# A ViT block with a soft mixture of experts: token tiles loaded first, a new order of the work ahead of the first expert, and the phi scaling moved to VectorE

## What was changed

`WARM_UP` goes from 4 to 11. SyncE issues the tokenizer's weights and the first two token tiles ahead of the attention weights. All sort keys ahead of the first expert are new, on four engines. The scaling of phi leaves ScalarE (eight activations of 192 columns with a scale for each partition) and becomes two VectorE multiplications of 768 columns by a broadcast factor.

```diff
@@ -29,7 +29,7 @@
 EO_IN = 2 * 16
 LN_EPS = 1e-5
 L2_EPS2 = 1e-24
-WARM_UP = 4
+WARM_UP = 11
 PIECES = 6
 FILL = 5
 SB = S // 2
@@ -237,12 +237,12 @@
             def tokens_in(t):
                 sp.dma_start(xTs[:, t, :, :], xT[t]).then_inc(tok_in[t], 16)
 
+            sp.dma_start(eog[:, 0:PK + 1, :], wtokT).then_inc(wtok_in, 16)
+            tokens_in(0)
+            tokens_in(1)
             for part, done in ((slice(0, VC), attn_in), (slice(VC, None), vo_in)):
                 sp.dma_start(wat[:, part], wattnA[:, part]).then_inc(done, 16)
                 sp.dma_start(watC[:, part], wattnC[:, part]).then_inc(done, 16)
-            sp.dma_start(eog[:, 0:PK + 1, :], wtokT).then_inc(wtok_in, 16)
-            tokens_in(0)
-            tokens_in(1)
             tokens_in(2)
             sp.dma_start(phi_in_rows[:, :], phi).then_inc(phi_in, 16)
             tokens_in(3)
@@ -333,8 +333,8 @@
                 pool.wait_ge(rE_up, t + 1)
                 weights(dwn, 0, t, rE).then_inc(dwn_up, 1)
 
-            turns((w1_first, (19.7, 34.9,)), (w2_first, (38.1, 42.0,)), (pow1, (12.8, 15.1, 17.9, 23.1,)),
-                  (phi_pow, (18.1,)), (pow2, (25.8, 33.5, 37.5, 40.8,)), (first_dwn, (41.4, 46.3, 46.8, 50.0,)))
+            turns((pow1, (8.7, 10.8, 14.1, 21.1,)), (phi_pow, (15.2,)), (pow2, (22.5, 26.4, 30.1, 33.2,)),
+                  (first_dwn, (33.8, 37.6, 39.0, 41.0,)), (w1_first, (23.0, 41.3,)), (w2_first, (34.1, 44.2,)))
             pool.wait_ge(tE_up, 1)
 
             def body(j, first, last):
@@ -360,13 +360,6 @@
                 for c in range(4 * half, 4 * half + 4):
                     x = nc.scalar.activation(junk[:, c, :], phT[:, c, :], ACT.Square, accum_out=pss[:, c:c + 1])
                 x.then_inc(phsq_up, 1)
-
-            def phi_scale(half):
-
-                act.wait_ge(phs_up, 1)
-                for c in range(4 * half, 4 * half + 4):
-                    x = nc.scalar.activation(phT[:, c, :], phT[:, c, :], ACT.Copy, scale=phs[:, c:c + 1])
-                x.then_inc(phin_up, 1)
 
             def phi_hi(part):
 
@@ -498,14 +491,14 @@
             def gelu_table(_):
                 nc.scalar.preload_act_table(ACT.Gelu)
 
-            turns((fold_vo, (9.3,)), (phi_squares, (12.1, 15.1,)), (phi_scale, (21.5, 23.4,)),
-                  (phi_hi, (27.7, 32.1,)), (x1T, (14.5, 19.6, 25.2, 25.9,)), (keys, (17.8, 24.7, 28.9, 30.0,)),
-                  (values, (21.1, 22.8, 35.0, 36.3,)), (exps, (20.1, 26.7, 31.1, 35.3,)),
-                  (pT, (23.1, 29.7, 33.3, 37.8,)), (xnT, (30.7, 38.4, 40.2, 43.1,)),
-                  (spread, (29.5, 34.8, 38.8, 42.3,)), (near_exp, (38.1, 44.6, 45.8, 48.5,)),
-                  (far_copy, (39.1, 39.7, 42.5, 45.2, 46.4, 47.1, 50.5, 52.5,)), (far_exps, (43.5, 49.6, 53.6, 56.1,)),
-                  (expert_max, (56.3,)), (slots_hi_first, (51.2, 53.4,)), (gelu_table, (57.4,)),
-                  (lambda e: w1_split(e, e, e, 0), (18.3, 33.6,)), (lambda e: w2_split(e, e, e, 0), (36.7, 41.0,)))
+            turns((fold_vo, (15.7,)), (x1T, (12.3, 13.1, 20.3, 23.9,)), (keys, (15.4, 16.2, 23.1, 26.9,)),
+                  (values, (17.7, 23.6, 27.4, 29.8,)), (exps, (17.9, 18.8, 25.1, 29.0,)),
+                  (pT, (20.1, 23.4, 27.3, 30.2,)), (xnT, (24.7, 30.4, 33.5, 36.3,)),
+                  (spread, (23.8, 27.6, 32.6, 34.9,)), (near_exp, (30.8, 36.6, 37.2, 39.6,)),
+                  (far_exps, (39.9, 40.7, 45.1, 46.0,)), (expert_max, (46.9,)), (gelu_table, (47.3,)),
+                  (phi_squares, (13.5, 10.9,)), (phi_hi, (22.1, 26.0,)),
+                  (far_copy, (31.5, 32.2, 35.0, 36.8, 37.5, 38.1, 41.6, 42.9,)), (slots_hi_first, (42.3, 43.5,)),
+                  (lambda e: w1_split(e, e, e, 0), (16.6, 27.8,)), (lambda e: w2_split(e, e, e, 0), (20.6, 38.6,)))
 
             def body(j, first, last):
                 for u in range(2):
@@ -710,6 +703,13 @@
                 nc.vector.tensor_copy(gqk[:, 0, :], Y[:, 0, 0:D1])
                 nc.vector.tensor_copy(gqk[0:DC1, 1, :], Y[0:DC1, 1, 0:D1]).then_inc(gqk_up, 1)
 
+            def phi_scale(half):
+
+                dve.wait_ge(phs_up, 1)
+                c = slice(4 * half, 4 * half + 4)
+                nc.vector.tensor_tensor(phT[:, c, :], phT[:, c, :], phs[:, c].unsqueeze(2).broadcast_to([P, 4, D]),
+                                        ALU.mult).then_inc(phin_up, 1)
+
             def phi_sums(_):
 
                 dve.wait_ge(phsq_up, 2)
@@ -745,14 +745,14 @@
                 link(nc.vector.tensor_reduce(uS[:, :], uE[:, :, :], AX.X, ALU.add))
                 nc.vector.reciprocal(ru[:, :], uS[:, :]).then_inc(gate_up, 1)
 
-            turns((fold_qk, (7.8,)), (phi_sums, (17.8,)), (phi_lo, (29.1, 34.6,)),
-                  (stats1, (11.6, 13.9, 16.7, 21.7,)), (norm1, (13.5, 15.9, 23.1, 23.8,)),
-                  (score_max, (19.2, 26.1, 30.4, 33.5,)), (prob_sums, (21.2, 27.8, 33.4, 38.0,)),
-                  (residual, (24.5, 32.2, 36.1, 39.5,)), (norm2, (26.6, 34.2, 38.2, 41.8,)),
-                  (xnT_lo, (31.2, 39.1, 43.2, 44.4,)), (less_near_max, (37.4, 43.8, 45.1, 47.8,)),
-                  (sums, (38.6, 45.7, 46.3, 49.4,)), (far_max, (40.7, 46.7, 49.9, 53.6,)),
-                  (less_far_max, (42.2, 48.4, 50.0, 54.9,)), (token_max, (55.2,)),
-                  (slots_lo_first, (51.0, 56.0,)))
+            turns((fold_qk, (11.7,)), (phi_sums, (15.0,)), (stats1, (7.4, 9.6, 12.9, 19.8,)),
+                  (norm1, (9.3, 11.4, 17.1, 22.3,)), (score_max, (16.7, 18.2, 24.6, 28.5,)),
+                  (prob_sums, (18.7, 19.7, 26.6, 30.6,)), (residual, (21.2, 25.1, 28.9, 32.0,)),
+                  (norm2, (23.1, 27.0, 31.2, 34.4,)), (xnT_lo, (26.2, 30.9, 34.1, 36.8,)),
+                  (less_near_max, (30.1, 35.7, 36.2, 38.9,)), (sums, (31.5, 37.1, 38.5, 40.4,)),
+                  (far_max, (33.1, 37.5, 40.8, 43.7,)), (token_max, (45.9,)), (phi_lo, (23.4, 27.3,)),
+                  (slots_lo_first, (42.9, 46.4,)), (less_far_max, (34.7, 39.4, 41.9, 44.9,)),
+                  (phi_scale, (17.4, 18.8,)))
             dve.wait_ge(far_exp, NT)
 
             def body(j, first, last):
@@ -967,13 +967,12 @@
                         if t == NT - 1:
                             x.then_inc(sl_mm, 1)
 
-            turns((tok, (9.3, 11.6, 14.4, 19.5,)), (fold_qk, (5.6,)), (fold_vo, (7.8,)),
-                  (t1, (14.0, 19.1, 24.4, 24.9,)), (keys, (16.6, 22.8, 27.0, 28.4,)),
-                  (vv, (17.7, 21.6, 33.2, 34.1,)), (scores, (18.4, 25.4, 29.6, 32.6,)),
-                  (pT, (22.4, 28.1, 32.2, 37.2,)), (attend, (23.8, 31.5, 35.5, 38.8,)),
-                  (t2, (30.2, 35.1, 39.3, 42.6,)), (phi_T, (26.0, 30.5,)),
-                  (logits, (36.1, 37.6, 39.6, 40.9, 43.8, 45.1, 46.3, 49.1,)),
-                  (slots_first, (47.6, 47.6, 47.6, 50.6,)), (keep_busy, (50.7,)))
+            turns((tok, (5.2, 7.2, 10.7, 17.6,)), (fold_qk, (9.2,)), (fold_vo, (12.9,)),
+                  (t1, (10.5, 12.7, 19.5, 22.8,)), (keys, (14.2, 15.1, 22.0, 25.7,)), (vv, (16.5, 19.9, 23.1, 26.8,)),
+                  (scores, (16.0, 17.1, 23.7, 27.4,)), (pT, (19.7, 21.8, 26.6, 29.9,)),
+                  (attend, (20.5, 24.4, 27.9, 31.3,)), (t2, (24.2, 28.3, 33.0, 35.8,)),
+                  (slots_first, (38.7, 39.2, 40.9, 41.4,)), (phi_T, (20.9, 24.9,)),
+                  (logits, (28.6, 30.1, 31.7, 33.2, 34.6, 36.0, 37.2, 39.7,)), (keep_busy, (42.3,)))
 
             def f1_pair(a, j, u):
```

## The computation

```python
h = patches @ W.T + b                       # tokenizer, 768 -> 192
h = h + attention(layernorm(h))             # q, k, v, o of 192x192, softmax over the 64 tokens of an image
x = layernorm(h)
xn   = x / |x|                              # l2 norm over the features
phin = scale * phi / |phi|                  # phi is (192, 32 experts, 32 slots), norm over axis 0
logits = einsum('bld,des->bles', xn, phin)
d_w = softmax(logits, axis=-1)              # over an expert's 32 slots
c_w = softmax(logits over all e*s)
slots = einsum('bld,bles->besd', xn, d_w)
eo = gelu(slots @ w1[e] + b1[e]) @ w2[e] + b2[e]   # 32 experts, hidden 768
out = h + einsum('bkd,blk->bld', eo, c_w)
```

## Where the time went without the edit

| | |
|---|---|
| time, median of 3 runs | 313.62 us (313.41 to 315.53) |
| the profiled execution's own time | 314.26 us |
| its span in the trace | 312.5 us |
| TensorE (PE) busy | 301.0 us, 96% |
| VectorE (DVE) busy | 245.8 us, 79% |
| ScalarE (ACT) busy | 226.4 us, 72% |
| GpSimd (POOL) busy | 59.7 us, 19% |

### Its profile

One profiled execution on the slowest core, in us unless ns is written; L12 is line 12 of the kernel. 1 busy time (PEld: TensorE's weight loads), 2 busy tenths in 40 slices (PEclk: granted clock), 3 DMA queues, 4 the chain that ended last, 5 costly groups with the idle time before them and its releaser, 6 DMA issues.

```text
span 312.5 us, 7586 instructions
## 1 busy us (share of the span) xinstructions
PE 301.0 (96%) x2590; PEld 280.8 (90%) x2590; DVE 245.8 (79%) x436; ACT 226.4 (72%) x494; POOL 59.7 (19%) x107
## 2 busy tenths in 40 slices
PE   8998989999999999999999999999999999998995
PEld 6797658899989998999899999999999999998993
DVE  1156889798978897789788978797879787979752
ACT  1287867978786887678767877787779676967740
POOL 1053691106000600060006000600060006000000
PEclk9999999999999999999999999999999999999999
DMA  6991000029463728292819291919191919190212
GB/s 221 414 413 36 1 2 0 2 50 306 130 226 102 254 75 281 46 310 51 304 38 316 39 312 33 320 34 318 31 302 49 285 67 290 64 297 35 52 32 69
DMA packets 20430, 48.50 MB, mean 155 GB/s; under 512 B 2266, under 2 KB 11452, under 8 KB 20412
## 3 DMA queue, kind: packets, MB, share of 16 engines
q1 hardware_dynamic: 20412, 48.26, 48.4%
HBM read 41.56 MB, written 0.39 MB: 134 GB/s over the span
## 4 chain that ended last, share of the span: by engine, by line
PE 68%; DVE 11%; ACT 7%; POOL 4%; issue 4%; DMA 4%; SPq 1%; DVEq 0%; ACTq 0%; POOLq 0%
PE R L1053 21%; PE R L992 18%; PE R L1008 9%; PE R L1054 9%; PE Y L1069 4%; ACT hf L408 4%; PE R L950 3%; DMA pe_exp<-xT_dram 2%; POOL w1l L319 2%; PE R L842 2%; DMA eog<-eot 2%; DVE hl L584 2%; DVE pe_exp L679 1%; POOL w2s L327 1%; PE R L1089 1%
## 5 line engine op out<-in xcount | busy, mean ns | idle before, releaser
L1053 PE MATMUL R<-w2s,hh 128*128 128x384 f32 x384 | 113.5, 364 | 1.4 <-DVE eot L772 0.8
L1054 PE MATMUL R<-w2s,hl 128*128 128x192 f32 x384 | 96.2, 250 | 0.0
L408 ACT ACTIVATE hf<-R,raw 128x256 f32<-128x256 f32 x192 | 74.0, 504 | 26.4 <-PE R L1008 26.4
L1053 PEld LDWEIGHTS R<-w2s,hh 128*128 128x128 f32 x384 | 72.1, 188 | 4.7 <-issue 2.0
L1054 PEld LDWEIGHTS R<-w2s,hl 128*128 128x128 f32 x384 | 73.4, 191 | 0.0
L584 DVE TENSOR_TENSOR hl<-hf,hh 128x512 fp32r<-128x512 f32 x96 | 65.7, 712 | 2.6
L992 PE MATMUL R<-xABh,w1h 128*128 128x256 f32 x192 | 56.6, 295 | 0.2 <-DVE xCl L600 0.2
L992 PE MATMUL R<-xABl,w1h 128*128 128x256 f32 x192 | 54.2, 282 | 0.0
L992 PE MATMUL R<-xABh,w1l 128*128 128x256 f32 x192 | 54.2, 282 | 0.0
L309 POOL TENSOR_TENSOR dwn<-pe_exp,rE 128x128 f32 (+1 forms) x32 | 18.2, 592 | 175.3 <-DVE rE L705 172.1
L581 DVE CAST hh<-hf 128x512 fp32r<-128x512 f32 x64 | 28.1, 440 | 21.9 <-ACT hf L408 21.3
(11 more groups left out here) (186 smaller groups left out, 431.9 us busy)
## 6 DMA issues: line engine op xcount, KB each, us to landing
raw<-wts_dram SPq DMA_DIRECT2D x32, 579.0 KB, 6.0
raw<-wts_dram SPq DMA_DIRECT2D x32, 576.0 KB, 4.1
eog<-eot SPq DMA_DIRECT2D x56, 96.0 KB, 3.0
pe_exp<-xT_dram SPq DMA_DIRECT2D x4, 384.0 KB, 7.1
phi_in_rows<-phi_dram SPq DMA_DIRECT2D x1, 768.5 KB, 8.7
phi_in_rows<-eot SPq DMA_DIRECT2D x8, 96.0 KB, 2.8
eog<-wtokT_dram SPq DMA_DIRECT2D x1, 672.0 KB, 5.8
wat<-wattnA_dram SPq DMA_DIRECT2D x1, 193.0 KB
```

The source lines that it names most:

```text
L408: g = nc.scalar.activation(hf[:, at:at + ROWS], f1_bank_of(slot // 2, par, k)[:, m * ROWS:(m + 1) * ROWS], ACT.Gelu, bias=raw[:, slot, W1 ...
L1053: mm(bank[:, 0:2 * D], hh[:, par, t, rows], w2s[:, par, t, :], start=(t == 0), stop=False)
L1054: x = mm(bank[:, 0:D], hl[:, par, t, rows], w2s[:, par, t, 0:D], start=False, stop=(t == HT - 1))
```

## Timing with the edit

New time over old: 0.9841, so faster.

The kernel after takes 308.50 us (median of 4 runs, 308.23 to 308.79), the kernel before on the same chip 313.78 us. The ratio is 0.9841 (95% interval 0.9801 to 0.9882), 5.3 us less.

What follows compares the result with a forecast made beforehand. Ahead of the first expert a chain of transfer, first token tile, statistics and GpSimd weight splits was the bound, afterwards TensorE's pace. 2.5 + 4.2, about 6.8 us with a little warming, gave 306.8 us, range 304.2 to 310.2.

Steps and rivals of the forecast that it cites:

- only the work ahead of the first expert is at stake: From the first expert on, TensorE's pace holds unchanged; only its pair's start (52.34 us) and first gelu (57.36 us) were priced.
- The start is worth 2.5 us: Kernel head: with token data and weights leading the queue, the first tile could start some 2.5 us earlier than 9.37.
- The open term for the warming: First token tile: whether longer warming also makes it run at the faster pace was left open, up to 1.8 us more.
- The splits on GpSimd give 4.2 us: First w1 and w2 splits moved behind the norm powers: up to 3.32 + 3.35 us leave the chain, 4.2 counted.
- Phi's scaling is a side matter: Phi scaling ahead of the first expert: 3 us leave ScalarE, 1.8 us load VectorE, which is about half idle there.
- VectorE becomes the next limit: Ahead of the first expert: VectorE limits next once the splits leave the chain, so only 4.2 us were counted for them.
- The way to the other side: Engines wait in fixed sequence for later attention data or weights, second w1 split (3.3 us) behind first expert; near 315 us.

## Review

### Why the prediction was right about the time and wrong about where the gain comes from

The main cause: the change brings the first expert forward, by an earlier start and by a better order behind it. The first gelu moved from 57.36 to 51.65 us and the time by 5.3 us (308.50 against 313.78 us); behind the first gelu nothing changed, 255.1 us were left before and 255.4 us after. Built up step by step, the start (tokens loaded first, tiles ahead of the folds, longer warming) on the kernel before gave 1.4 us (312.08 against 313.52 us), the new sequences of all four engines, with phi still scaled on ScalarE, another 1.5 us (310.61 us), and phi's move to VectorE the last 2.1 us (308.50 us). The shares depend on what else is there: the new order with phi on VectorE but with the old start gave 2.75 us (310.77 us), and the start on top of it 2.3 us.

**That only the work ahead of the first expert is at stake.** Right: 255.1 and 255.4 us behind the first gelu.

**The start is worth 2.5 us.** About what it gave inside the finished order, 2.3 us, but partly by luck, since on the kernel before it gave 1.4 us. The prediction expected the first tile to start some 2.5 us earlier and to carry that through. In fact the first statistics start 4.45 us earlier (8.79 instead of 13.24 us): the tiles start 3.4 us earlier (6.00 instead of 9.37 us), as warming ends at 6.2 us and not near 6.9 us, and the first two take 4.62 us instead of 5.71 us. But on the kernel before the first statistics came 5.28 us earlier and the first gelu only 2.57 us. Phi landed at 13.1 us there, 13.2 us before; its squares and its scaling on ScalarE then stood in the chain, and two weight splits on GpSimd behind them.

**The open term for the warming.** The prediction left up to 1.8 us open and counted only a little. With 4 warming multiplications in place of 11 in the new kernel the time was 309.31 us, some 0.8 us above the whole change, with intervals that overlap (0.9838 to 0.9906 and 0.9801 to 0.9882). In its trace TensorE idled 2.4 us for the tokens, where with 11 it was busy from 1.14 us on without a pause, and the first two tiles took 5.93 instead of 4.62 us. But with one and the same old start the first tile's 12 passes took from 2.23 to 3.78 us in five traces, so that what the warming is worth stays open.

**The splits on GpSimd give 4.2 us.** This is the step that failed. The prediction took 3.32 us and 3.35 us, two splits that stood in the chain ahead of a power, as removable, and struck off a third for VectorE. (It passed over a third split in the same chain, 2.93 us at 34.33 us, which the new sequence moves too.) GpSimd's new sequence alone on the kernel before gave nothing: 313.15 against 313.10 us, interval 0.9960 to 1.0026. A split's length in the chain is not what its removal gives back. VectorE's own waits in the kernel before were short:

```profile
25.55 0.38 DVE L623 TENSOR_SCALAR xn<-h,mv,rstd 128x192 f32<-128x192 f32 x1 [1.54 <-POOL rstd L299]
...
41.67 0.45 DVE L651 TENSOR_SCALAR xnp<-h,mv,pwr 128x192 f32<-128x192 f32 x1 [0.39 <-POOL pwr L303]
```

1.54 us for the last first-norm power and 0.39 us for the last second-norm power. With the splits out of the way the last first-norm power started 1.24 us earlier, and ScalarE's scaling of phi stood in the chain in the split's place. And the same sequence puts the second expert's splits beside VectorE's last two subtractions of 896 columns, which take 1.39 and 1.45 us there, 1.09 us each before: some 0.7 us at the very end of the stage go back.

The order as a whole was worth 2.75 us with the old start (310.77 us) and 3.6 us on top of the new one (312.08 to 308.50 us), not so far from 4.2 us, but not by the splits. With GpSimd's sequence and phi's move on the kernel before there was no gain (ratio 1.0008, 0.9970 to 1.0046); with the new sequences of TensorE, ScalarE and VectorE added to them, and the old start kept, there were 2.75 us (0.9910, 0.9876 to 0.9944).

**Phi's scaling is a side matter, 3 us off ScalarE and 1.8 us onto VectorE with room for it.** The size was right, 0.95 us for each multiplication. But the prediction gave the move neither a gain nor a risk, and it had both. In the finished kernel, with the scaling put back on ScalarE, the time was 310.61 us, 2.1 us more: TensorE waited 2.18 us for a copy queued behind the scalings, and in the 4 us that followed the mean granted clock was 0.64 of full speed. On the kernel before, the move alone cost 4.6 us (317.71 us): a weight split on GpSimd ran beside the two multiplications, they took 1.26 us each and the split 4.74 us, TensorE idled for 2.7 of 4 us, and the granted clock was 0.50, the 1.2 GHz level, in the next 4 us. With GpSimd's new sequence added, the multiplications took 0.95 us again, the clock stayed at 1.00, and the loss was gone, but no gain came either.

**VectorE becomes the next limit.** Right. From the first statistics to the first gelu VectorE idled 10.85 us before and 7.09 us after, while its work grew from 33.27 to 35.77 us; the chain after is nearly all VectorE's from 17.9 to 49.2 us.

**The way to the other side, waits for attention data or for the second w1 split, which now come later.** It did not happen: TensorE was busy in all of 6 to 28 us, VectorE waited for no transfer, and the second w1 split was done at 47.7 us, ahead of the first gelu.

So 6.8 us were forecast and 5.3 us measured: 4.2 us were put down to GpSimd's splits, which by themselves gave nothing, while the order's gain came only with the other engines' sequences and with phi's move, which had no term of their own. That the sum came within 1.7 us of the time is in part luck. What stays open is how much each of the sequences of TensorE, ScalarE and VectorE brings, and what the longer warming is worth.

### What to carry to other kernels

A part that stands in the chain is worth only what its consumers really wait for: before counting it off, read the waits of the engine that is nearly full and take the smaller number, here 1.54 and 0.39 us instead of 3.32 and 3.35 us. Parts of a reordering have to be judged together, as one of them (phi's scaling on VectorE) cost 4.6 us alone and was worth 2.1 us inside the finished order. When a feeder engine is loaded, look at what TensorE does meanwhile: an idle stretch costs its own length, and twice here a slower clock behind it as well. And before reading a difference of a microsecond out of two traces, compare traces of kernels that start alike: here their first statistics alone differed by up to 1.35 us.

### What the runs showed of the hardware

GpSimd and VectorE slowed each other where both read two operands from SBUF. A subtraction of 896 columns on VectorE took 1.08 to 1.09 us alone and 1.38 to 1.49 us beside a weight split, a multiplication of 768 columns 0.95 us and 1.26 us. A split of six pieces took 2.93 to 3.40 us with no such instruction beside it and 4.74 us beside the two multiplications. The Trainium skill says in GPSIMD Engine Reference, section "Key points", that GpSimd shares its SBUF interfaces with VectorE and contends with instructions of two SBUF inputs; these traces agree. Which side pays was not the same everywhere: with the first split placed early in the kernel after, the multiplications took 0.96 and 1.09 us and the split 4.84 us.

TensorE's granted clock, as a share of 2.4 GHz, was 0.50 in the 4 us behind a stretch in which it had been busy for 1.29 of 4 us, and averaged 0.64 behind one with 1.82 of 4 us; it was 1.00 again in the whole stretch of 28 to 32 us in the second case. In the kernel before it was busy for 2.56 us of 40 to 44 us, and the clock stayed at 1.00.

At the head of the kernel the granted clock reads 1.00 from the first slice, though the passes there run at two paces: 12 passes of 192 columns on the first token tile took 3.78 us and on a later tile 1.97 us. When the faster pace came differed between executions with the same start: the first tile's 12 passes took 3.78, 3.75, 3.69, 3.20 and 2.23 us in five traces with the old start. The granted clock doesn't show this; the durations of the passes do.
